# A transformer layer whose feed-forward phase takes two batches at a time, and the first V product at another place

## What was changed

Phase two takes two batches in a step: `hidden` uses 512 columns and two banks each for gate and hidden (two sets in place of four), and the work between runs on 512 columns. The preparation of the next two batches moves into the step that precedes them. Two hidden tiles in place of four are made ahead, in the last step of phase one. V of batch 0 moves from slot 1 of step -1 to the end of step -2, and matmuls that nobody reads are added there and in slots 1 to 3 of step -1.

```diff
-EARLY_SLOTS = {0: (0,), 3: (1, 2), 5: (3,)}
-EARLY = 4
+EARLY_SLOTS = {0: (0,), 3: (1,)}
+EARLY = 2
+NP = B // 2
...
-        gh = [mx[:, 0, :], mx[:, 1, :], st[:, 0, :], st[:, 1, :]]
+        gh = [mx, st]
...
             # GpSimd, phase two
                 for j in range(HT):
-                    if has(b):
+                    if has_two(s) and not (isinstance(s, int) and s == NP - 1 and j == HT - 1):
                         low(j)
...
+                    if j == 0 and has_two(s + 1) and has_two(s):
+                        wait(pool, xt_ready, s * 2 + (B + 2))
+                        prepare(s * 2 + 2, s * 2 + (B + 2))
...
-                    if j == 3 and late(b + 1):
-                        low_part(q, b + (B + 1))
-                if has(b + 2):
-                    wait(pool, xt_ready, b + (B + 2))
-                    prepare(b + 2, b + (B + 2))
+                    if j == 3 and has_two(s + 1) and has_two(s):
+                        low_norm(0)
+                    if j == 4 and has_two(s + 1) and has_two(s):
+                        wait(pool, xt_ready, s * 2 + (B + 3))
+                        prepare(s * 2 + 3, s * 2 + (B + 3))
+                    if j == 6 and has_two(s + 1) and has_two(s):
+                        low_norm(1)
+                if has_two(s):
+                    add_bias(0)
+                    add_bias(1)
...
             # ScalarE, phase two, after the tanh of tile j
+                    if has_two(s) and has_two(s + 1):
+                        if j == 0:
+                            squares(s * 2 + 2, s * 2 + (B + 2))
+                        if j == 2:
+                            norm(0)
+                        if j == 3:
+                            squares(s * 2 + 3, s * 2 + (B + 3))
+                        if j == 6:
+                            norm(1)
...
             # TensorE
+            def first_values(par):
+                for t in range(TT):
+                    op = by_tokens(g_c, lambda l, k: xn[:, par, l, k, :], 2, t)
+                op.then_inc(v_ready, 1)
...
                     if u == 7:
-                        keep_busy(8)
+                        pe.wait_ge(attn_lo, 4)
+                        first_values(p)
+                        keep_busy(14, mx[:, 0, :])
+                if isinstance(i, int) and i == -1 and u in (1, 2, 3):
+                    pe.wait_ge(v_done, 1)
+                    keep_busy(3)
...
-            def hidden(j, b, par):
+            def hidden(j, s, par):
                 if j == 0:
-                    wait(pe, xn_ready, b + (B + 1))
-                if j >= 4:
-                    wait(pe, h_done[j - 4], b + 1)
+                    wait(pe, xn_ready, s * 2 + (B + 2))
+                if j >= 2:
+                    wait(pe, h_done[j - 2], s + 1)
...
                 for n, off in enumerate((GATE, HIDDEN)):
-                    op = product(gh[j % 4][:, n * L:(n + 1) * L],
+                    op = product(gh[j % 2][:, n, :],
                                  lambda l, k: w_ffn[:, l, off + k * HID + j * P:off + k * HID + (j + 1) * P],
-                                 lambda r, k: xn[:, par, r, k, :], KT)
+                                 lambda r, k: xp[par][:, :, r, k, :], KT)
...
+            def ffn_step(s, p):
+                last = isinstance(s, int) and s == NP
                 for j in range(HT):
+                    if has_two(s) and not (isinstance(s, int) and s == 0 and j < EARLY):
+                        hidden(j, s, p)
+                    if j < 2 and has_two(s - 1) and not last:
+                        output(HT - 2 + j, s - 1)
...
+                    elif has_two(s):
                         if j == 3:
+                            output(0, s)
                         if j >= 3:
+                            output(j - 2, s)
+                    if j == 1 and has_two(s) and has_two(s + 1):
+                        wait(pe, xs_ready, s * 2 + (B + 3))
                         transposed_tokens(t2, xt_ready)
+                    if j == 5 and has_two(s) and has_two(s + 1):
+                        wait(pe, xs_ready, s * 2 + (B + 4))
+                        wait(pe, xn_full_ready, s * 2 + (B + 3))
+                        transposed_tokens(t2, xt_ready)
```

More of the change, by code:

```diff
@@ L39 @@
 HS = SLOTS // HALVES
-EARLY_SLOTS = {0: (0,), 3: (1, 2), 5: (3,)}
-EARLY = 4
-FIRST_OUTPUTS = {4: (0,), 5: (1, 2), 6: (3, 4), 7: (5,)}
+EARLY_SLOTS = {0: (0,), 3: (1,)}
+EARLY = 2
+NP = B // 2
+FIRST_OUTPUTS = {2: (0,), 3: (1,), 4: (2,), 5: (3,), 6: (4,), 7: (5,)}
 ROWS = SUBS * DH
@@ L89, in build @@
         weight_sq = sb("weight_sq", [P, D])
-        half = sb("half", [P, TT])
+        half = sb("half", [P, 2 * TT])
         sq_junk = sb("sq_junk", [P, TT, D])
@@ L114, in build @@
         crow = sb("crow", [P, 2, 3, D])
[L115 to L118, removed]
+        stats = sb("stats", [P, 2 * TT, 6])
+        mv = sb("mv", [P, 2 * TT, 2])
+        vare = sb("vare", [P, 2 * TT])
+        rstd3 = sb("rstd3", [P, 2 * TT])
         cond_w = prob[0:CD, 0:7, 1, :]
@@ L123, in build @@
         row_tmp = [o_tok[0:B, 0, :], o_tok[0:B, 1, :], tmp[0:B, 0, :], tmp[0:B, 1, :]]
-        h_hi, h_lo = qs
-        h_full = prob[:, :, 0, :]
-        th, ug = prob[:, 0:4, 1, :], prob[:, 4:8, 1, :]
+        h_hi, h_lo = (qs[n][:].rearrange("p (j b) q -> p j (b q)", b=2) for n in range(2))
+        h_full = prob[:, 0:4].rearrange("p j t q -> p j (t q)")
+        th, ug = (prob[:, n:n + 2].rearrange("p j t q -> p j (t q)") for n in (4, 6))
         v_flat = [v[p][:].rearrange("p t h d -> p (t h d)") for p in range(2)]
-        xw = v_flat[0][:, 0:TT * D].rearrange("p (t d) -> p t d", t=TT)
-        res = v_flat[1].rearrange("p (c t d) -> p c t d", c=2, t=TT)
+        xw, res = (v_flat[n].rearrange("p (c t d) -> p c t d", c=2, t=TT) for n in range(2))
+        xp = [xn[:], ks[0][:].rearrange("p (b r k) q -> p b r k q", b=2, r=2)]
+        crows = [crow[:], plain(ks[1][:]).rearrange("p s q -> p (s q)")[:, 0:6 * D].rearrange("p (b n d) -> p b n d", b=2, n=3)]
         qk_dram = nc.dram_tensor("qk_scratch", (2, 2, SUBS, P, KT * L), f32, kind="Internal").ap()
@@ L170, in build @@
         y_scaled, x2_ready = sem("y_scaled"), sem("x2_ready")
-        gh_ready, tanh_done, ug_done, hl_done = mx_ready, exp_done, max_done, st_ready
+        gh_ready, tanh_done, ug_cone, hl_done = mx_ready, exp_done, max_done, st_ready
         h_done, hh_done = sems("h_done", HT), sems("hh_done", HT)
-        crow_in, x2b_done, y2_ready, y2_scaled = sems("crow_in", 2), sem("x2b_done"), sem("y2_ready"), sem("y2_scaled")
+        crow_in, x2b_done, y2_ready, y2_scaled = sems("crow_in", 2), sem("x2b_done"), sems("y2_ready", 2), sem("y2_scaled")
+        y20_scaled, res0_done = sem("y20_scaled"), sem("res0_done")
         x3_done, bn_done, mv_done, var_done, rstd3_done = (
@@ L187, in has_norm, with has_two @@
             return not isinstance(n, int) or 0 <= n < B + 2
-        def late(b):
-            return not isinstance(b, int) or 2 <= b < B
+        def has_two(s):
+            return not isinstance(s, int) or 0 <= s < NP
         def not_second(i):
@@ L224, in phase2, with has_pair @@
         def phase2(eng, step):
-            for b in range(2):
-                step(b, b)
-            with eng.Fori(0, (B - 4) // 2) as t:
+            for s in range(2):
+                step(s, s)
+            with eng.Fori(0, (NP - 4) // 2) as t:
                 for u in range(2):
                     step(t * 2 + (2 + u), u)
-            for b in range(B - 2, B + 1):
-                step(b, b % 2)
+            for s in range(NP - 2, NP + 1):
+                step(s, s % 2)
         def scores(u, b):
             return mx if isinstance(b, int) and b == B - 1 and u % 2 else st
+        def has_pair(i):
+            return not isinstance(i, int) or i > -1
         def splits_weights(i):
@@ L353, in _, with out_step @@
             phase1(sp, step)
-            def out_step(b, p):
-                if has(b):
-                    wait(sp, res_done, b - 1)
-                    apart(sp)
[L360 to L364, removed]
+            def out_step(s, p):
+                if has_two(s):
+                    if isinstance(s, int) and s == 1:
+                        sp.wait_ge(st_ready[SLOTS - 1], B)
+                    wait(sp, res_done, s - 1)
+                    apart(sp)
+                    sp.dma_start(crows[p], crow_dram[bass.ds(s * 2, 2), ALPHA2:SHIFT + 1].partition_broadcast(P)).then_inc(crow_in[p], 16)
+                if has_two(s - 1):
+                    for b in range(2):
+                        wait(sp, res_done if b else res0_done, s)
+                        apart(sp)
+                        sp.dma_start(a["out"][s * 2 - 2 + b].rearrange("(t p) d -> p t d", p=P), res[:, b, :, :]).then_inc(out_st[b], 16)
             phase2(sp, out_step)
-            for p in range(2):
-                sp.wait_ge(out_st[p], 16 * (B // 2))
+            for b in range(2):
```

(216 more changed lines are left out.)

5 lines of the change are left out of this document (removed).

## What the kernel has to compute

```python
# x: (16, 256, 256), cond: (16, 64); 16 heads of 16; hidden width 1024
def ada(x, t, gw, bw):
    r = x * rsqrt(mean(x * x, -1) + 1e-6)
    return (t @ gw.T)[:, None] * r + (t @ bw.T)[:, None]

x = x + (t @ attn_alpha_w.T)[:, None] * attention(ada(x, t, attn_gamma_w, attn_beta_w), W_q, W_k, W_v, W_o)
n = ada(x, t, ffn_gamma_w, ffn_beta_w)
x = x + (t @ ffn_alpha_w.T)[:, None] * (silu(n @ gate_w.T) * (n @ hidden_w.T) @ out_w.T + out_b)
out = (layernorm(x) * w + b + tanh(t @ lin_w.T + lin_b)[:, None]) * w + b
```

## The kernel as it stood

| what | value |
|---|---|
| median of 3 runs | 620.52 us (619.37 to 620.72) |
| the profiled execution, its span | 621.73 us, 619.9 us |
| PE, DVE, ACT, POOL busy | 596.9, 441.4, 341.3, 301.9 us |
| 400 to 560 us: PE, DVE, ACT, POOL busy of 160 us | 160.00, 110.64, 77.27, 110.86 us |
| granted TensorE clock, 12 to 24, 24 to 36, 36 to 48, 48 to 60 us | 0.86, 0.75, 0.50, 0.89 |
| granted clock, 60 to 600 us | 1.00 |
| ScalarE tanh of 256 columns; exponential of 1024 | 0.376; 1.026 us |
| VectorE product of 256 columns; maxima of 1024 | 0.42; 1.22 us |
| ScalarE high part, GpSimd low part, of 256 columns | 0.416, 0.83 us |
| GpSimd mean square | 0.19 us |

### Its profile

One profiled execution on the slowest core, in us unless ns is written; L12 is line 12 of the kernel. 1 busy time (PEld: TensorE's weight loads), 2 busy tenths in 40 slices (PEclk: granted clock), 3 DMA queues, 4 the chain that ended last, 5 costly groups with the idle time before them and its releaser, 6 DMA issues.

```text
span 619.9 us, 14934 instructions
## 1 busy us (share of the span) xinstructions
PE 596.9 (96%) x5542; PEld 516.8 (83%) x5542; DVE 441.4 (71%) x808; ACT 341.3 (55%) x720; POOL 301.9 (49%) x371
## 2 busy tenths in 40 slices
PE   8789999999999999999989999999999999999994
PEld 8666777777777777777657999999999999999993
DVE  7556778878777878777863577667666766776764
ACT  2316776677776677767664444444444444444441
POOL 7222144343434334424310566777667766777743
PEclk9858999999999999999999999999999999999998
DMA  6948876777877767786401010111111111011110
GB/s 164 257 136 228 230 216 211 189 206 194 247 209 198 200 207 186 226 218 179 112 10 63 3 32 23 34 42 42 42 42 42 42 42 41 19 25 42 44 43 34
DMA packets 39659, 73.11 MB, mean 118 GB/s; under 512 B 4648, under 2 KB 17576, under 8 KB 39624
## 3 DMA queue, kind: packets, MB, share of 16 engines
q1 hardware_dynamic: 39624, 72.64, 41.6%
HBM read 42.60 MB, written 29.43 MB: 116 GB/s over the span
## 4 chain that ended last, share of the span: by engine, by line
PE 89%; DMA 3%; DVE 3%; issue 1%; SPq 1%; POOL 1%; ACT 1%; DVEq 0%; POOLq 0%; ACTq 0%
PE g L803 23%; PE mx L803 14%; PE st L803 14%; PE pv L1032 10%; PE st L1016 8%; PE pv L803 7%; PE mx L974 6%; PE g L858 2%; PE g L838 2%; DVE neg_max L664 2%; DMA qs<-nmt 1%; PE g L917 1%; DMA ks<-qk_scratch 1%; PE pv L853 1%; PE g L828 1%
## 5 line engine op out<-in xcount | busy, mean ns | idle before, releaser
L664 DVE TENSOR_REDUCE neg_max<-mx 128x4 f32<-128x1024 f32 x128 | 156.4, 1222 | 55.1 <-PE mx L974 54.6
L517 ACT ACTIVATE prob<-st 128x1024 f32<-128x1024 f32 x124 | 127.2, 1026 | 81.6 <-PE st L1016 78.2
L449 POOL TENSOR_TENSOR qs<-prob,qs 128x256 fp32r<-128x256 f32 x128 | 105.1, 826 | 83.1 <-ACT qs L589 82.7
L589 ACT ACTIVATE qs<-prob 128x256 fp32r<-128x256 f32 x128 | 53.2, 416 | 126.0 <-DVE prob L745 125.9
L803 PE MATMUL st<-xn,w_ffn 128*128 128x256 f32 x768 | 100.9, 281 | 0.0
L803 PE MATMUL mx<-xn,w_ffn 128*128 128x256 f32 x768 | 99.9, 279 | 0.0
L803 PEld LDWEIGHTS mx<-xn,w_ffn 128*128 128x128 f32 x768 | 93.8, 188 | 0.4 <-issue 0.4
L803 PEld LDWEIGHTS st<-xn,w_ffn 128*128 128x128 f32 x768 | 93.7, 188 | 0.0
L1032 PE MATMUL pv<-prob,v 128*32 128x256 f32 x1024 | 68.5, 385 | 1.7 <-ACT pv_sb L524 1.7
L803 PE MATMUL pv<-w_ffn,qs 128*128 128x256 f32 x384 | 65.5, 278 | 1.0 <-POOL qs L449 1.0
L803 PE MATMUL g<-xn,w_attn 128*128 128x256 f32 x384 | 64.2, 309 | 0.9 <-POOL xn L398 0.9
(11 more groups left out here) (93 smaller groups left out, 882.1 us busy)
## 6 DMA issues: line engine op xcount, KB each, us to landing
qs<-qk_scratch SPq DMA_DIRECT2D x64, 192.0 KB, 4.4
ks<-qk_scratch SPq DMA_DIRECT2D x64, 192.0 KB, 5.1
qk_scratch<-qn SPq DMA_DIRECT2D x16, 512.0 KB, 2.8
qk_scratch<-kn SPq DMA_DIRECT2D x16, 512.0 KB, 5.5
crow<-cond_rows SPq DMA_DIRECT2D x16, 384.0 KB, 3.7
x_sb<-in_x SPq DMA_DIRECT2D x16, 256.0 KB, 5.3
qk_scratch<-qn SPq DMA_DIRECT2D x16, 256.0 KB, 3.5
qk_scratch<-kn SPq DMA_DIRECT2D x16, 256.0 KB, 6.1
```

Source lines behind the costliest of these rows:

```text
L449: gp.tensor_tensor(h_lo[:, j, :], h_full[:, j, :], plain(h_hi[:, j, :]), ALU.subtract).then_inc(hl_done[j], 1)
L517: sc.activation(prob[:, k:k + 2, :, :].rearrange("p k t q -> p (k t q)"), scores(u, i)[:].rearrange("p e n -> p (e n)"), ACT.Exp, scale=SC ...
L589: sc.activation(h_hi[:, j, :], h_full[:, j, :], ACT.Copy).then_inc(hh_done[j], 1)
L664: ve.reduce_max(neg_max[:, u // HS, :, 0, u % HS, :], mx[:].rearrange("p e (t k) -> p e t k", t=TT), AX.X, negate=True).then_inc(max_done[ ...
```

## Expected

TensorE was taken to bound the second phase, its matmuls following without a gap. Sum: 620.5 - 13 + 14 + 3.5 + 4.5 + 2.5 - 4.5 = 627.5 us, range 612 to 635.

## Measured

The changed kernel took 646.86 us (median of 4 runs, 644.85 to 647.11) beside 620.62 us for the kernel before: ratio 1.04, 95% interval 1.0369 to 1.0431. The profiled span grew from 619.9 to 644.9 us, 25.0 us.

The account below looks back on a forecast made before the run.

Parts of the forecast that it names:

- the 14 that were forecast: Second phase, both transposes of a step: TensorE waits 1.1 us for the next rows, 13 times in all, plus 14 us.
- The chain: Second phase, tanh through products, parts, mean square and power to scaling, with drain and handoffs: 6.5 us against TensorE's 5.4 us.
- a matmul of 512 columns at 215 ns, for minus 13 us: Second phase, hidden products: each of 64 pairs of hidden blocks falls from 2.78 to 2.58 us, minus 13 us.
- The start of the phase: plus 4.5 us: Second phase's first transposes stand behind the preparation, which ScalarE reaches only after the attention output: TensorE idles some 4.5 us.
- The end: plus 2.5 us: End of the kernel: the tail handles two batches, plus 2.5 us.
- The normalised rows 0.5 us late, plus 3.5 us: Second phase: the low part of the second normalised batch comes 0.5 us late seven times, plus 3.5 us.
- V moved, minus 4.5 us: Step -1: with V gone and the clock held, eight slots take 14.5 us, not 19 us, minus 4.5 us.

## Review

### Why the prediction was wrong

The direction was right, slower, and so was the main cause; 627.5 us with a range up to 635 was too low, since the kernel took 646.86. It missed by a gain that was not there and by a start and an end that cost more; a loss that did not come made up for 3.5 us of it.

**The main cause: GpSimd prepares the next rows behind a low part.** The prediction had TensorE wait about 1.1 us at 13 transpositions because the preparation stands behind the low part of tile 0 or 4. The trace shows 13 waits of 0.82 to 0.93 us, which make the way from output to hidden product 1.10 us longer on average, together 14.3 us for the 14 that were forecast. (The chain was added up to 6.5 us from pieces that give 6.6, with a VectorE product at 0.66 us that took 0.69.) With both preparations put ahead of the low part and nothing else changed, the kernel took 627.64 us in place of 646.86, and these 13 waits were gone: this order is the cause of some 19 of the 26 us by which the kernel became slower, the start of the phase included. With only the second preparation ahead it took 638.89 us, and six of the 13 waits stayed.

**The step that failed: a matmul of 512 columns at 215 ns, for minus 13 us.** No run shows 215 ns. It takes 233 ns (12 in 2.80 us), twice the 116 to 117 of one with 256 columns. So 64 tiles gained nothing. With the hidden products cut into matmuls of 256 columns the kernel took 643.77 us, not more. The estimate had taken part of the 116 ns for a weight load that would hide behind twice the columns; at twice the columns the time doubled, so nothing was there to hide. This term is the largest part of the miss of 19 us.

**The start of the phase: plus 4.5 us was too little.** The wait for the first prepared rows, 3.94 us, was foreseen, and the order of ScalarE's and GpSimd's work behind the attention output as its reason. Two things were left out. One is 1.41 us of idling ahead of the attention output, where a hidden tile had stood before; with it and the transposes, the way to the first hidden products grew by 6.3 us. The other is the clock: after the 3.94 us of idling, the granted clock was 0.50 from 345 to 350 us, and one tile ran at this lower level, 5.03 us instead of 2.89. Together plus 8.4 us. With both preparations ahead of the low part, the idling was 1.25 us and the clock stayed at 1.00; the 1.41 us remained.

**The end: plus 2.5 us, measured 4.5.** From the last hidden tile to the end the kernel took 16.5 us instead of 12.0; with the preparations ahead it still took 16.6. A last step of two batches leaves more work on the last tile before the last output product is through, 2.3 us, and twice the statistics and scalings on VectorE behind it, 2.2 us, with nothing to hide them.

**The normalised rows 0.5 us late, plus 3.5 us: did not happen.** GpSimd ended the second low part at 411.45 us, and TensorE's next hidden products started at 411.54, when its output block was through: the rows were ready 0.09 us ahead. In none of the steps did TensorE wait for them.

**V moved, minus 4.5 us.** Step -1 did run at full clock and ended 5.0 us sooner. Half of it was lost behind a DMA wait of 2.3 us, 1.4 us longer than before, and a fall of the clock after it; 2.7 us were left at the end of phase one in this trace. The kernel before with this part alone took 620.50 us beside 621.23 (95% interval of the ratio 0.9971 to 1.0031), no measurable gain.

By measured terms: 619.9 us of span before, less 2.7, plus 8.4 at the start of the phase, 14.3 in waits and 4.5 at the end gives 644.4; 0.5 us of the 644.9 are not accounted for.

### What to carry to other kernels

When two batches are joined, an engine that had slack on average can come onto the path by the order of its own program: the work that another engine asks for at a fixed place belongs ahead of work that itself waits on a long chain. A gain per column has to be measured on a matmul of the same shape and type before it enters a sum. Larger steps lengthen the end and the start, where nothing hides them, even if the steps themselves cost the same.

### What the runs showed of the hardware

Products of 512 and of 256 columns stand side by side in TensorE's timeline of the kernel after:

```profile
407.32 2.96 PE L852 MATMUL st<-ks,w_ffn 128*128 128x512 f32 x12
410.12 0.87 PE L1133 MATMUL pv<-w_ffn,qs 128*128 128x256 f32 x6
410.83 0.87 PE L1133 MATMUL g<-w_ffn,qs 128*128 128x256 f32 x6
```

At a granted clock of 1.00, 12 matmuls of 128 rows and 512 columns took 2.80 us and 6 of 256 columns 0.71 us: 233 and 118 ns each, 0.46 ns a column in both, each with a weight load of its own. In the second phase the time goes with the columns and not with the number of matmuls (24 of 256 columns took 2.82 us in the kernel with narrow products). The Trainium skill, "TensorE: Matmul & The Clock Gate", Back-to-back issue gap, gives for the isolated gap between two matmuls at full clock the columns divided by 2.4 GHz plus 2.5 ns; by that an estimate of 109 ns for 256 columns and 216 for 512. The matmuls here, 118 and 233 ns, are 8% above it; here the measurement decides, and why they are above it, no run here shows.

In the middle of a busy kernel the clock fell to its lower level (1.2 GHz) behind 3.94 us without work, and again behind 3.93 and 3.91 us at the same place in the kernels with only the second preparation ahead and with the narrow products. It did not fall there behind 1.41 and 1.25 us in the kernel with both preparations ahead. The one tile that ran at the lower level took 419 ns a matmul, 1.8 times the 233 at full clock.
